# Attention context through a 512x512 product of tokens and query probabilities

### Which function is being tuned?

```python
x = x + conv(layernorm_over_channels(x))          # x: (16, 512, 32, 32), n = 1024 tokens
t = tokens(x); t = t + ffn(layernorm(t))          # Haar transform, interpolation, fc1, gelu, fc2

def conv(x):                                      # per image: 8 heads of 64 channels
    q, k, v = split(w_qkv @ x)                    # each (512, 1024)
    k = softmax(k, over tokens)
    q = softmax(q, over the 64 channels of a head)
    qv = einsum('bhct,bhdt->bhcd', q, v)
    out = einsum('bhcd,bhdn->bhcn', qv, k)
    return w_proj @ out + b_proj
```

### Which lines change?

The value projection and the product with the query probabilities change their order: G = (normed tokens) x (query probabilities) is summed over the 8 chunks into four PSUM banks (512x512), split once, and multiplied with the value weights once per image. For it the normed tokens are needed with tokens on the partitions: each chunk's high and low part goes through a DMA transpose on the SyncE queue. The softmax's division moves from the value to the query. The first four query chunks of image 0 are plain fp32 products of centred tokens and staged weights, with each token's inverse deviation applied in the exponential. The sums over channels of the first norm go to GpSimd for all quarters. Loads of the key and value weights, the second image and the small arrays are issued from ScalarE.

```diff
+RAW = 4
+XT_DEPTH = 4
 ...
-        vn_hi = sb("vn_hi", [P, DEPTH, C], F16)
-        vn_lo = sb("vn_lo", [P, DEPTH, C], F16)
+        gq = sb("gq", [P, 2 * J, C], F16)
+        xt_hi = sb("xt_hi", [P, XT_DEPTH, C], F16)
+        xt_lo = sb("xt_lo", [P, XT_DEPTH, C], F16)
 ...
+        gram = [ring[j // 2][:, j % 2, :] for j in range(J)]
+        q_banks = (ring[2][:, 0, :], qv_flat, ring[2][:, 1, :])
 ...
 SyncE
+            def transposed(b, t):
+                i = b * CHUNKS + t
+                if b:
+                    sp.wait_ge(xlo1, t // 4 + 1)
+                elif t < 2:
+                    sp.wait_ge(xlo_first, 2)
+                else:
+                    sp.wait_ge(xlo0, t // 2 * 2)
+                if i >= XT_DEPTH:
+                    sp.wait_ge(g_used.sem, i - XT_DEPTH + 1)
+                for to, x in ((xt_hi, xn_hi), (xt_lo, xn_lo)):
+                    sp.dma_start_transpose(to[:, i % XT_DEPTH, :]..., x[:, t, :, :]...).then_inc(xt_in[i % XT_DEPTH], 16)
 ...
 GpSimd
-            for q in range(DIRECT, FIRST):
-                first_sum(q)
+            first_sum(0)
+            first_square_sum(0)
 ...
-            def v_low(b, t):
 ...
 ScalarE
+            load_weights(K_PART)
+            act.dma_start(xb[:, 1, :, :], x_dram[1]).then_inc(x1_in, 16)
+            load_weights(V_PART)
 ...
-            def v_high(b, t):
+            def gram_high(b):
+                wait(act, g_used, b, CHUNKS)
+                for j in range(J):
+                    copy(g_hi[:, j, :], gram[j], scale=G_SCALE).then_inc(g_hi_r.sem, 1)
 ...
 VectorE
-                stt(heads(vn[:, t % 2, :]), heads(v_bank), V_SCALE, spread(q_inv[:, t % 2, :]), ALU.mult,
-                    ALU.mult).then_inc(v_norm.sem, 1)
+                tt(bank, bank, spread(q_inv[:, t % 2, :]), ALU.mult).then_inc(q_norm.sem, 1)
 ...
+            def gram_low(b):
+                for j in range(J):
+                    wait(dve, g_hi_r, b, j + 1)
+                    stt(g_lo[:, j, :], gram[j], G_SCALE, g_hi[:, j, :], ALU.mult, ALU.subtract).then_inc(g_lo_r.sem, 1)
 ...
             first_centre(0)
             query_max()
             weight_diagonal(Q_PART)
+            q_shift_chunk(0, 0)
+            first_inverse(0)
+            first_centre(1)
+            first_scale(0)
             weight_scale(Q_PART)
-            first_scale(0)
+            q_normal(0, 0)
+            first_low()
+            q_shift_chunk(0, 1)
+            q_low(0, 0)
+            first_centre(2)
+            first_inverse(1)
+            q_normal(0, 1)
+            first_centre(3)
+            first_scale(1)
             weight_low(Q_PART)
 ...
 TensorE
             def chunk(b, t):
                 if t >= DEPTH:
-                    wait(pe, v_norm, b, t - DEPTH + 1)
                     wait(pe, eq_lo_r, b, t - DEPTH + 1)
 ...
-                projection(t, V_PART).then_inc(v_full.sem, 1)
 ...
+            def raw_query(t, cs):
+                for c in cs:
+                    ...
+                    last = nc.tensor.matmul(q_bank(t), xc[:, c, t * P:t * P + P], stage[Q_PART][:, c, :], start=c == 0,
+                                            stop=c == J - 1)
 ...
-            def qv_chunk(b, t):
-                for p in range(PAIRS):
-                    s = slice(p * P, p * P + P)
-                    last = split3(nc, qv_bank[:, p, :], eq_hi[:, i, s], eq_lo[:, i, s], vn_hi[:, i, s],
-                                  vn_lo[:, i, s], t == 0 and p == 0, t == CHUNKS - 1, True)
+            def gram_chunk(b, t):
+                pe.wait_ge(xt_in[i % XT_DEPTH], 32 * (i // XT_DEPTH) + 32)
+                wait(pe, eq_lo_r, b, t + 1)
+                ...
+                for j in range(J):
+                    js = slice(j * P, j * P + P)
+                    last = split3(nc, gram[j], xt_hi[:, x, js], xt_lo[:, x, js], eq_hi[:, q, :], eq_lo[:, q, :],
+                                  t == 0, t == CHUNKS - 1)
+
+            def query_value(b):
+                wait(pe, g_lo_r, b, J)
+                ...
+                for p in range(PAIRS):
+                    for j in range(J):
+                        last = split3(nc, qv_bank[:, p, :], g_hi[:, j, ps], g_lo[:, j, ps], wq_hi[:, j, w],
+                                      wq_lo[:, j, w], p == 0 and j == 0, j == J - 1, True)
 ...
             keep_warm(WARM_UP)
             first_mean(0)
             keep_warm(WARM_MEAN)
+            raw_query(0, range(J))
             first_variance(0)
             weight_spread(Q_PART)
-            keep_warm(WARM_SPREAD)
+            raw_query(1, range(0, 2))
             first_mean(1)
-            for t in range(2):
-                first_query(t, HI_HI)
 ...
+            raw_query(1, range(2, J))
+            first_mean(2)
+            raw_query(2, range(J))
+            first_mean(3)
+            first_variance(1)
+            raw_query(3, range(J))
+            gram_chunk(0, 0)
+            first_variance(2)
+            gram_chunk(0, 1)
 
             for b in range(B):
-                for t in range(0 if b else 2, CHUNKS):
+                for t in range(0 if b else RAW, CHUNKS):
                     chunk(b, t)
                     if t >= 2:
-                        qv_chunk(b, t - 2)
+                        gram_chunk(b, t - 2)
 ...
                 k_tile(b, 0)
-                qv_chunk(b, 6)
+                for t in (6, 7):
+                    gram_chunk(b, t)
 ...
                 k_tile(b, 1)
-                qv_chunk(b, 7)
+                query_value(b)
```

More of the change, by code:

```diff
@@ L89, in first_part, with chunks @@
     return slice(q * FT, q * FT + FT)
+def chunks(ap):
+    return ap.rearrange("p j (t n) -> p t j n", n=P)
 def rows(k):
@@ L252, in program @@
         stat = (nbank[:, :], qv_flat)
[L253 to L258, removed]
+        hbank = [ring[H_RING[i // 2]][:, i % 2, :] for i in range(RING)]
+        obank = [[ring[1][:, m, :] for m in range(MT)], [nbank[:, :], qv_flat]]
+        gram = [ring[j // 2][:, j % 2, :] for j in range(J)]
+        q_banks = (ring[2][:, 0, :], qv_flat, ring[2][:, 1, :])
+        spread_max = {Q_PART: gram[2][:, 0:P], K_PART: nbank[:, 0:P], V_PART: nbank[:, 0:P]}
+        mean0 = [gram[0][:, 0:FT], gram[1][:, 0:FT], nbank[:, 0:FT], gram[3][:, 0:FT]]
+        var0 = [gram[0][:, FT:H], gram[1][:, FT:H], nbank[:, FT:H], nbank[:, 0:FT]]
+        warm = gram[3][:, FT:FT + P]
         guess_row = (r0[:, :], r_sq[:, :])
@@ L311, in program @@
         xs0, xhi0, xlo0 = sem("x0_scaled"), sem("xn0_hi_ready"), sem("xn0_lo_ready")
+        xlo_first, on_diagonal, inv_col_r = sem("xn0_lo_first"), sem("inverse_on_diagonal"), sem("inverse_columns")
+        xt_in = [sem(f"xt_in{i}") for i in range(XT_DEPTH)]
         xs1, xhi1, xlo1 = sem("x1_scaled"), sem("xn1_hi_ready"), sem("xn1_lo_ready")
@@ L381, in _ @@
             sp.dma_start(ident[:, :], ident_dram).then_inc(ident_in, 16)
-            load_weights(V_PART)
             for q in range(1, FIRST):
                 load_first(q)
[L385 to L398, removed]
+            for t in range(CHUNKS):
+                transposed(0, t)
+            for u in range(4):
+                load_unit(u)
+            for t in range(2):
+                transposed(1, t)
+            load_unit(4)
+            for t in range(2, 4):
+                transposed(1, t)
+            load_unit(5)
+            transposed(1, 4)
+            load_unit(6)
+            for t in range(5, CHUNKS):
+                transposed(1, t)
+            wait(sp, k_full, 1, PAIRS)
+            sp.dma_start(w2[:, :, :], fc2_dram).then_inc(fc2_in, 16)
+            load_unit(7)
             for b in range(B):
@@ L479, in first_low @@
                     pool.wait_ge(xhi0, 2 * q + k + 1)
-                    add(xn_lo[:, rows(k), first_part(q)], xc[:, rows(k), first_part(q)],
-                        xn_hi[:, rows(k), first_part(q)], ALU.subtract).then_inc(xlo0, 1)
+                    add(xn_lo[:, rows(q), rows(k), :], chunks(squares0[q][:, rows(k), :]),
+                        xn_hi[:, rows(q), rows(k), :], ALU.subtract).then_inc(xlo0, 1)
             def channel_pairs(b, h):
@@ L510, in z_add @@
                 add(xb[:, b, j, :], xb[:, b, j, :], pairs[b][:, j // 2, :], ALU.add).then_inc((z_r[0], z_base)[b], 1)
-            for q in range(DIRECT, FIRST):
-                first_sum(q)
-            first_low(1)
[L516 to L533, removed]
+            first_sum(0)
+            first_square_sum(0)
+            first_sum(1)
+            first_sum(2)
+            first_square_sum(1)
+            first_sum(3)
+            first_square_sum(2)
+            first_low(1)
+            first_square_sum(3)
+            for q in (2, 3):
+                first_low(q)
+            pool.wait_ge(x1_in, 16)
+            for h in range(2):
+                channel_pair(n1, xb[:, 1, :, :], h)
+                channel_sum(n1, h)
+            for h in range(2):
+                square_pair(n1, sq_c1, h)
+                square_sum(n1, h)
```

(108 more changed lines are left out.)

293 lines of the change are left out of this document (141 added, 152 removed).

### Where does the old version spend its time?

One profiled execution on the slowest core, in us unless ns is written; L12 is line 12 of the kernel. 1 busy time (PEld: TensorE's weight loads), 2 busy tenths in 40 slices (PEclk: granted clock), 3 DMA queues, 4 the chain that ended last, 5 costly groups with the idle time before them and its releaser, 6 DMA issues.

```text
span 315.3 us, 3948 instructions; the slowest of 8 cores (312.4 to 315.3 us)
## 1 busy us (share of the span) xinstructions
PE 300.7 (95%) x1484; PEld 199.5 (63%) x1484; DVE 226.1 (72%) x301; ACT 173.1 (55%) x251; POOL 159.9 (51%) x97
## 2 busy tenths in 40 slices
PE   8899999999999999999999999999997999999990
PEld 7754454555547884454555447888785888888860
DVE  0599895997689997796668748994895698522252
ACT  1578856247677503264654565717896965444410
POOL 1033759878990006446567450766384819990000
PEclk9999999999999999999999999999998899999997
DMA  6998800000040427400000005600000000041017
GB/s 175 276 353 295 232 14 1 2 0 0 2 133 0 133 70 196 137 3 0 0 2 0 2 1 193 202 6 0 0 0 3 0 0 2 0 200 68 2 52 214
DMA packets 10259, 23.41 MB, mean 74 GB/s; under 512 B 1024, under 2 KB 3200, under 8 KB 9856
## 3 DMA queue, kind: packets, MB, share of 16 engines
q1 hardware_dynamic: 10240, 23.15, 23.9%
HBM read 18.96 MB, written 4.19 MB: 73 GB/s over the span
## 4 chain that ended last, share of the span: by engine, by line
PE 83%; ACT 5%; DMA 4%; POOL 3%; DVE 1%; SPq 1%; DVEq 1%; issue 1%
PE ring L98 22%; PE ring L100 22%; PE ring L99 22%; DMA tokens<-in_x 4%; PE qv_bank L100 2%; PE qv_bank L98 2%; PE qv_bank L99 2%; PE ring L1437 2%; PE ring L1324 2%; PE qv_bank L1354 1%; POOL total L573 1%; PE norm_bank L98 1%; ACT ring L740 1%; PE norm_bank L100 1%; PE norm_bank L99 1%; PE norm_bank L1241 1%
## 5 line engine op out<-in xcount | busy, mean ns | idle before, releaser
L98 PE MATMUL ring<-wq_hi,xn_hi 128*128 128x512 f16 x120 | 45.5, 379 | 1.1 <-POOL xn_lo L480 0.5
L99 PE MATMUL ring<-wq_lo,xn_hi 128*128 128x512 f16 x120 | 45.5, 379 | 0.0
L100 PE MATMUL ring<-wq_hi,xn_lo 128*128 128x512 f16 x120 | 45.5, 379 | 0.0
L1084 DVE TENSOR_TENSOR h_lo<-ring,h_hi 128x512 fp32r<-128x512 f32 x32 | 22.1, 689 | 31.5 <-PE qv_bank L100 20.3
L740 ACT ACTIVATE ring<-ring,fc1b 128x512 f32<-128x512 f32 x32 | 21.1, 660 | 31.0 <-PE ring L100 31.0
L460 POOL TENSOR_TENSOR vn_lo<-vn,vn_hi 128x512 f16<-128x512 f32 x16 | 19.4, 1213 | 25.6 <-ACT vn_hi L591 25.6
L1007 DVE SCALAR_TENSOR_TENSOR w<-fc_staged,interp_taps,w 128x512 f32<-128x512 f32 x24 | 25.0, 1041 | 0.5
L98 PE MATMUL ring<-ek_hi,mt 128*128 128x512 f32 x64 | 25.3, 395 | 0.0
L98 PE MATMUL ring<-ll_hi,w_hi 128*128 128x512 f32 x64 | 25.3, 395 | 0.0
L99 PE MATMUL ring<-ll_lo,w_hi 128*128 128x512 f32 x64 | 25.1, 393 | 0.0
L100 PE MATMUL ring<-ll_hi,w_lo 128*128 128x512 f32 x64 | 25.1, 393 | 0.0
(11 more groups left out here) (212 smaller groups left out, 789.1 us busy)
## 6 DMA issues: line engine op xcount, KB each, us to landing
fc_staged<-in_fc_rows SPq DMA_DIRECT2D x8, 1024.0 KB, 7.2
out_dram<-tokens SPq DMA_DIRECT2D x8, 512.0 KB, 3.2
tokens<-in_x SPq DMA_DIRECT2D x4, 512.0 KB, 12.8
tokens<-in_x SPq DMA_DIRECT2D x1, 2048.0 KB, 19.0
w<-in_fc_t SPq DMA_DIRECT2D x1, 2048.0 KB, 7.7
staged<-in_wqkv_t SPq DMA_DIRECT2D x2, 512.0 KB, 7.3
staged_v<-in_wqkv_t SPq DMA_DIRECT2D x1, 1024.0 KB, 10.6
staged<-in_wqkv_t SPq DMA_DIRECT2D x1, 1024.0 KB, 13.9
```

The lines of the kernel that those rows point to most:

```text
L98: nc.tensor.matmul(out, a_hi, b_hi, start=start, stop=False, skip_group_check=skip)
L99: nc.tensor.matmul(out, a_hi, b_lo, start=False, stop=False, skip_group_check=skip)
L100: return nc.tensor.matmul(out, a_lo, b_hi, start=False, stop=stop, skip_group_check=skip)
L1084: tt(h_lo[:, i % RING, :], hbank[i % RING], h_hi[:, i % RING, :].bitcast(F32), ALU.subtract).then_inc(h_lo_r.sem, 1)
```

### How fast was the old version?

| | |
|---|---|
| median of 3 runs | 317.48 us (316.41 to 364.05) |
| profiled execution, its own time | 317.1 us |
| its span, slowest core | 315.3 us (312.4 to 315.3 over the cores) |
| TensorE (PE) busy | 300.7 us, 95% |
| VectorE (DVE) busy | 226.1 us, 72% |
| ScalarE (ACT) busy | 173.1 us, 55% |
| GpSimd (POOL) busy | 159.9 us, 51% |
| chain that ended last | PE 83%, ACT 5%, DMA 4%, POOL 3% |
| granted TensorE clock, slowest core | 0.988 |

### What did the forecast say?

TensorE was taken to bound the kernel from 16 us until the MLP. Savings of 5.4, 4.5, 2.4 and 1.7 us against 3.6 us more gave -10.4 us; with 2 us of new waits, 309 us was likeliest, range 303 to 317 us.

### Did it help?

Run time went up by 10.0%.

| | before | after |
|---|---|---|
| median of four runs each, side by side | 317.36 us | 356.49 us (348.65 to 370.43) |
| profiled execution, its own time | 317.1 us | 349.33 us |
| its span, slowest core | 315.3 us | 347.2 us |
| TensorE busy | 300.7 us, 95% | 304.0 us, 88% |
| granted TensorE clock, slowest core | 0.988 | 0.947 |

The kernel became slower: the ratio is 1.100, with a 95% interval from 1.0975 to 1.1033.

The account below looks back on a forecast made before the run.

Parts of the forecast that it names:

- one 512-column product replaces another one to one: Loop over chunks: value projection, 12 fp16 matmuls in 2.59 us, replaced by a 512x512 product of 12 of the same shape.
- the product of queries and values becomes one of 48 matmuls: Per image, eight products of 12 matmuls (0.67 us each) become one of 48: 2.7 us less, 5.4 us in all.
- sums over channels shrink to about 0.45 us: At the start, sums go from four fp32 matmuls to one; rows of 1.99, 1.99, 1.89 us shrink: 4.5 us less.
- a raw fp32 query takes 3.5 us: First image's raw queries: sixteen fp32 matmuls, about 14 us, replace 48 fp16 ones, 10.4 us: 3.6 us more.
- the sums' new way over GpSimd costs nothing: At the start, the shortened channel sums run behind sums on GpSimd; no separate cost was named for these.
- raw queries fill the gaps in TensorE's program: Gaps of 1.13 and 0.62 us on TensorE can be filled by raw queries: 1.7 us less.
- 2 us of new waits: Before the first context products: allowance for VectorE's load, first softmaxes and scalings there, while weights and second image still load.
- the premise that TensorE bounds the kernel there: From 16 us until the MLP TensorE is busy nearly without a gap, so its work there counts in full.
- it ends slower if VectorE delays each early chunk: First image: TensorE stands some 12 us and loses its clock, about 322 us; slower by over 2% has chance 0.09.
- transposes that queue behind loads: First image: the other condition for ending slower, at about 322 us; slower by over 2% has chance 0.09.
- the split of the 512x512 sum hides under a key tile: Later in the kernel, the split is hidden under a key tile of 24 matmuls, 5.2 us.
- the prediction's sum: All savings and costs counted on TensorE's work together: -10.4 us, before 2 us allowed for new waits.

### Why was the prediction wrong?

309 us was predicted, 8 us less than before; the kernel took 349 us, 1.100 times as long as before [1.0975, 1.1033]. The prices of TensorE's work were nearly right. What was wrong was the step from them to the time, through waits that were allowed 2 us.

**The main cause.** After the change the start of the first image is not bounded by TensorE, as the prediction had it, but by a chain through VectorE, and the change put three holes into VectorE's program. Up to the first key tile VectorE did the same work as before (53.8 and 55.4 us), but was idle for 24.9 us of that stretch instead of 7.8 us. 9.8 us of it was spent waiting for ScalarE, which was issuing the loads given to it; 8.7 us for the last quarter's variance, ordered on TensorE behind a chunk (which ran at half the clock, 5.07 instead of 2.6 us) and a context product; and 2.9 us for the scale of the key weights behind another chunk and context product. The key tile started 21.2 us later. Closing the holes by the order of the program alone, with the arithmetic unchanged, gave back 18 of 32 us: the loads on SyncE again gave 9 us (340.1 us), the variance before the chunk 4.3 us (344 to 345 us), both together 14 us (335 us), and the scales of the weights a chunk earlier, on top of these and of a reordering in the second image that showed nothing, another 3.3 us (331.0 us, ratio 1.042 [1.038, 1.046]). In the other direction: with the first image's transposes left out (its context products read untransposed tokens), 2 MB more of loads were issued ahead of ScalarE's, the first hole grew from 9.8 to 22.7 us, and the kernel took 9.5 us more (358.5 us).

**Point by point.**

- That one 512-column product replaces another one to one: right, 12 matmuls in 2.6 us.
- That the product of queries and values becomes one of 48 matmuls in place of eight of 12, saving 2.7 us per image: its price was right. It runs from 107.5 to 110.2 us, 2.7 us:

```profile
L101 PE MATMUL qv_bank<-wq_hi,gq x32: 219/219/219, 107.5 to 211.4; 128*128 128x128 f16 x32
```

- That sums over channels shrink to about 0.45 us and that a raw fp32 query takes 3.5 us: right in size, 0.45 to 0.6 and 3.6 us, but at full clock only. A half query behind a standing TensorE took 3.20 us, and the four raw queries about 17.5 us in all instead of about 14. That the sums' new way over GpSimd costs nothing: TensorE waited 4.8 us for them in the profile.
- That raw queries fill the gaps in TensorE's program: half right. The first ran without a gap up to the first variance (13.59 to 17.04 us). The second stands in program order behind the spread of the weights' scale, which waited 6.38 us for VectorE.
- That "2 us of new waits" come before the first context products: **this is the step that failed**, and with it the premise that TensorE bounds the kernel there. Up to the first context product TensorE waited 15.7 us and in the first 100 us 29.6 us, against 4.2 us before in both stretches. The longest of these waits (us in total, times, longest):

```profile
PE ring L101 <- DVE gq L1040: 10.4, 5, 3.7
PE ring L1430 <- DVE row_max_diagonal L930: 6.4, 1, 6.4
PE ring L1415 <- POOL w L494: 4.8, 2, 3.5
```

  The first is for split queries, the second for VectorE's first hole, the third for GpSimd's sums. The trace of before showed VectorE nearly full between 20 and 30 us, and the prediction said so. It put 2 us on that without following whom VectorE itself would wait for. With VectorE's chain setting the pace, the work taken from TensorE came back as waits: in the head it was busy for 55.5 us instead of 58.7 us, and the head was 18.6 us longer. The diff showed the loads on ScalarE, and the kernel the maximum of the weights that comes behind them there, and the order of TensorE's program.
- That it ends slower if VectorE delays each early chunk and TensorE stands some 12 us and loses its clock, with 322 us: the right mechanism with under half its size, and with too small a chance. TensorE stood 25.4 us more in the first 100 us, and in the stretch from 20 to 30 us its granted clock was 0.66 instead of 1.00. The other half of that sentence, transposes that queue behind loads, did not make this kernel slow; it came up only once the holes were closed.
- That the split of the 512x512 sum hides under a key tile: no wait for it of any size is listed.

**What lay behind the key tile.** From there to the output product 8.0 us more were lost. Of these 6.6 us are work that moved: the context products of the last two chunks (5.2 us) and the value product (2.7 us) now run there, while before it was two small products (1.3 us). In the second image TensorE met a mean whose sum GpSimd had not finished. The two chunks ahead of it had become shorter, 2.6 instead of 5.2 us each, so TensorE reached it 5.4 us after the image's start (its first chunk) instead of 10.2 us. The sum was done 9.9 us after that start, where it had been 7.8 us in the kernel before; GpSimd itself waited 3.29 instead of 0.84 us for ScalarE. The first line below is the mean, the second starts the chunk after it, the third the context product that follows:

```profile
157.88 0.80 PE L1303 MATMUL norm_bank<-sum_hi,ones 128*128 128x512 f32 x1 [4.63 <-POOL sum_lo L460]
...
158.90 0.65 PE L101 MATMUL ring<-wq_hi,xn_hi 128*128 128x512 f16 x1
...
163.92 0.38 PE L101 MATMUL ring<-gq,xt_hi 128*128 128x512 f16 x1
```

The wait was 4.63 us, and the chunk behind it took 5.0 us (158.90 to 163.92) instead of 2.6 us. Less the 2.7 us that the value product saves in this image, that is about 4.4 of the 5.0 us lost there. Moving the mean a chunk later took the wait away, and waits for the first context products of the second image came in its place: about 0.9 us was gained, which can't be told from nothing.

**What stays open.** With the holes closed the kernel is still 13 us slower than before, where the prediction's sum would have it 10 us faster. On its slowest core the first key tile starts 5.2 us later than before, and 7.2 us more are lost behind it, where the 6.6 us of moved work lie. With about 7.5 us of VectorE's work left out as well (seven of eight heads without their maximum) 3.7 us came back: the key tile began at 69.1 to 72.0 us over the cores, about where it was before the change (70.0 to 72.7 us), and the first context product waited 5.67 us for transposes behind the loads. The kernel was still 10 us slower. With the transposition left out too it was 9 us slower (1.029 [1.026, 1.032]), which can't be told from that. So what is left after the holes lies partly in VectorE's work and, for the larger part, behind the key tile, where the one edit that was tried, the later mean, showed nothing. That the saved work of TensorE could be had by another order of the whole first image wasn't tried.

### What carries over to other kernels?

Before counting a saving on the engine that is busiest on average, find the engine that is full in the very stretch that the change touches, and go through that engine's new program instruction by instruction: for each, who delivers its input, and what stands ahead of it in the deliverer's program. An instruction that only issues a transfer is part of that order, and so is a matmul of half a microsecond whose place behind a chunk makes another engine wait. When work shrinks, look also for whom it covered: here a mean came before its sum was ready, mostly because the chunks ahead of it had become shorter.

### What did the runs show of the hardware?

- **Issuing DMAs from a computing engine can hold it for long.** Eight loads issued from ScalarE kept it from computing for 8.56 us, the last of them, of 4 KB, alone for 4.27 us; with 2 MB more issued ahead by another engine it was 21.45 us, and the last one 7.03 us. With the loads on SyncE VectorE's wait for ScalarE was 1.1 us instead of 9.8 us. The Trainium skill, "DMA: Bandwidth & Descriptors", section "Issuing engines are not separate DMA queues", says that DMAs of several engines run on the same 16 DMA engines, which fits the second number, and that the time to initiate one "is usually small relative to the DMA itself"; the 4.27 us for 4 KB, which landed 16.4 us after its issue, are not small, and the measurement decides.
- **VectorE and GpSimd slow each other.** VectorE splits three parts of the weights, each by a pair of operations of the same shape (128x1024, both inputs in SBUF). The query weights' pair took 2.47 us before, while GpSimd was idle:

```profile
16.72 2.47 DVE L912 SCALAR_TENSOR_TENSOR wq_lo<-staged,weight_scales,wq_hi 128x1024 f16<-128x1024 f32 x2
```

  The key weights' pair took 3.37 us before, beside GpSimd too, and 5.66 us after the change; why these two differ is not shown. In VectorE's timeline after the change

```profile
79.49 5.66 DVE L952 SCALAR_TENSOR_TENSOR wq_lo<-staged,weight_scales,wq_hi 128x1024 f16<-128x1024 f32 x2
```

  while GpSimd was summing:

```profile
79.52 2.35 POOL L447 TENSOR_TENSOR pair_sum<-tokens 128x1024 f32<-128x1024 f32 x1
```

  GpSimd's next two sums took 2.12 and 2.24 us beside it, where the same two had taken 1.36 and 1.26 us shortly before.
  The Trainium skill, "SBUF — State Buffer", section "SBUF: two separate sides", has the two share a pair of ports as an exclusive lock, which a VectorE operation with two SBUF inputs takes against a GpSimd operation that reads SBUF. The trace agrees in the direction and adds the price.
- **After a wait the clock was lower.** After 4.63 us without a matmul, the next chunk ran at the lower of the two levels (1.2 GHz): a matmul every 0.43 instead of 0.216 us, at a granted clock of 0.51 from 158.9 to 163.9 us. The context product behind that chunk ran at the upper level (2.4 GHz) again. The chunk took 5.0 instead of 2.6 us, so the wait cost 2.4 us beside its length. The same in the second hole of the first image: after 3.53 us without a matmul a chunk ran at 0.50 and took 5.07 us.
